# Signs on ScalarE and VectorE, low parts of the probabilities on VectorE, first low part ahead of the sixth head's maximum

## What was changed

ScalarE applies Sign to the gate and to the up projection, VectorE multiplies the two, and Pool's three operations on the signs go. VectorE makes all 16 low parts, Pool none. The first of them stands in VectorE's program between the maxima of head 4 and head 5.

```diff
-        LO_DVE = ((0, 2, 4, 6), (0, 2, 4, 6, NB - 1))
...
         # Pool
-            pool.wait_ge(u_own_ready, FC0)
-            g.tensor_tensor(out=sgn[:, :, :], in0=g_raw[:, :, 0:P], in1=sgn[:, :, :], op=ALU.mult).then_inc(sgn_step, 1)
-            pool.wait_ge(sgn_step, 1)
-            g.tensor_scalar(sgn[:, :, :], sgn[:, :, :], 0.0, 2.0, ALU.is_ge, ALU.mult).then_inc(sgn_step, 1)
-            pool.wait_ge(sgn_step, 2)
-            g.tensor_scalar(sgn[:, :, :], sgn[:, :, :], -1.0, None, ALU.add).then_inc(sgn_ready, 1)
...
-            for u in range(2):
-                for t in range(NB):
-                    if t not in LO_DVE[u]:
-                        pool.wait_ge(exp_ready if u == 0 else hi_dve, NB * u + t + 1 if u == 0 else t + 1)
-                        g.tensor_tensor(out=P_lo[:, t, :], in0=E[:, t, :], in1=P_hi[:, t, :].bitcast(fp32),
-                                        op=ALU.subtract).then_inc(lo_pool, 1)
         # TensorE, output_tile(u, t)
-                pe.wait_ge(*lo_of(u, t))
+                pe.wait_ge(lo_dve, NB * u + t + 1)
         # ScalarE
             gate_abs(2)
+            af(sgn[:, :, :], g_raw[:, :, 0:P], ACT.Sign).then_inc(sgn_g_ready, 1)
...
-                af(sgn[:, c, :], up_tile(c, 0)[:, 0:P], ACT.Copy).then_inc(u_own_ready, 1)
+                af(sgn_u[:, c, :], up_tile(c, 0)[:, 0:P], ACT.Sign).then_inc(u_own_ready, 1)
         # VectorE
             join_max(4, FC0)
+            dve.wait_ge(sgn_g_ready, 1)
+            dve.wait_ge(u_own_ready, FC0)
+            v.tensor_tensor(sgn[:, :, :], sgn[:, :, :], sgn_u[:, :, :], ALU.mult).then_inc(sgn_ready, 1)
...
             def split_exp(u, t):
-                if hi_by_vector(u, t) or t in LO_DVE[u]:
-                    dve.wait_ge(exp_ready, NB * u + t + 1)
+                dve.wait_ge(exp_ready, NB * u + t + 1)
                 if hi_by_vector(u, t):
                     v.tensor_copy(P_hi[:, t, :], E[:, t, :]).then_inc(hi_dve, 1)
-                if t in LO_DVE[u]:
-                    if hi_by_vector(u, t):
-                        dve.wait_ge(hi_dve, t + 1)
-                    v.tensor_tensor(P_lo[:, t, :], E[:, t, :], P_hi[:, t, :].bitcast(fp32), ALU.subtract).then_inc(lo_dve, 1)
+                    dve.wait_ge(hi_dve, t + 1)
+                v.tensor_tensor(P_lo[:, t, :], E[:, t, :], P_hi[:, t, :].bitcast(fp32), ALU.subtract).then_inc(lo_dve, 1)
...
             for hd in range(HH + 1):
                 head_max(hd)
+            split_exp(0, 0)
             head_max(HH + 1)
-            for t in range(NB):
+            for t in range(1, NB):
                 split_exp(0, t)
-                if 1 <= t <= 2:
+                if t <= 2:
                     head_max(HH + 1 + t)
```

More of the change, by code:

```diff
@@ L75, in xattn_ffn_two_layers @@
         amax, qs = sb("amax", [P, 5, 8]), sb("qs", [P, 5, 6])
-        sgn, o_own = sb("sgn", [P, FC0, P]), sb("o_own", [P, FC0, P])
+        sgn, sgn_u, o_own = sb("sgn", [P, FC0, P]), sb("sgn_u", [P, FC0, P]), sb("o_own", [P, FC0, P])
         A = sb("A", [D, NH, C])
@@ L147, in xattn_ffn_two_layers @@
             sem("gq_dve"), sem("gq_act"), sem("gabs_ready"), sem("sig_ready"), sem("uq_ready"), sem("pq_dve"), sem("pq_act"))
-        p_ready, sgn_step, sgn_ready, o_ready, down_ps = (sem("p_ready"), sem("sgn_step"), sem("sgn_ready"),
+        p_ready, sgn_g_ready, sgn_ready, o_ready, down_ps = (sem("p_ready"), sem("sgn_g_ready"), sem("sgn_ready"),
                                                           sem("o_ready"), sem("down_ps"))
@@ L154, in xattn_ffn_two_layers @@
         max_ps, max_ready, mrow_ps, mrow_ready = sem("max_ps"), sem("max_ready"), sem("mrow_ps"), sem("mrow_ready")
-        st_ps, exp_ready, hi_dve, lo_dve, lo_pool, pv_ps = (sem("st_ps"), sem("exp_ready"), sem("hi_dve"), sem("lo_dve"),
-                                                            sem("lo_pool"), sem("pv_ps"))
+        st_ps, exp_ready, hi_dve, lo_dve, pv_ps = (sem("st_ps"), sem("exp_ready"), sem("hi_dve"), sem("lo_dve"),
+                                                            sem("pv_ps"))
         out_ready, y_ps = sem("out_ready"), sem("y_ps")
@@ L183, in xattn_ffn_two_layers @@
                 "row of maxima": 1, "expert layer norm": 14}
-        def lo_of(u, t):
-            if t in LO_DVE[u]:
-                return lo_dve, len(LO_DVE[0]) * u + LO_DVE[u].index(t) + 1
-            return lo_pool, (NB - len(LO_DVE[0])) * u + t // 2 + 1
         def hi_by_vector(u, t):
```

## The program it belongs to

```
# layer 0, feed-forward in integers
h    = act_qdq(layernorm(x))
up   = act_qdq(h @ dequant(w_up).T);  gate = act_qdq(h @ dequant(w_gate).T)
gate = act_qdq(gate * fixed_qdq_u16(sigmoid(gate)))
x    = x + act_qdq(gate * up) @ dequant(w_down).T
# layer 1, cross attention, 8 heads, 1024 context tokens of width 96
sim  = q @ k.T * SCALE;  attn = softmax(1.5 * sim - 0.5 * mean(sim))
x    = x + concat(attn @ v) @ Wout + bout
# layer 1, mixture of 8 experts, two for each token
```

## Where the time went without the edit

| | before |
|---|---|
| median of 3 runs (lowest to highest) | 129.18 us (128.92 to 130.59) |
| the profiled execution: its time, and its span on the slowest core | 128.19 us, 125.8 us |
| spans of the eight cores | 124.1 to 125.8 us |
| mean granted TensorE clock of the cores | 0.946 to 0.973 |
| busy: TensorE, VectorE, ScalarE, Pool | 111.3 (88%), 79.9 (64%), 62.1 (49%), 39.9 us (32%) |
| Pool, `P_lo` of 128x512, 7 of them | 9.0 us, mean 1281 ns |
| VectorE, `P_lo` of 128x512, 9 of them | 7.4 us, mean 825 ns |

### One profiled run, no edit

The page is one execution under the profiler, slowest core; times in us unless marked ns, Lnnn a source line. Parts: engine busy times, 40 slices in busy tenths (PEclk is TensorE's granted clock), DMA queues, the critical chain, the costliest instruction groups (busy, mean ns, idle before and its releaser), DMA issues.

```text
span 125.8 us, 1970 instructions; the slowest of 8 cores (124.1 to 125.8 us)
## 1 busy us (share of the span) xinstructions
PE 111.3 (88%) x735; PEld 96.0 (76%) x735; DVE 79.9 (64%) x214; ACT 62.1 (49%) x127; POOL 39.9 (32%) x49
## 2 busy tenths in 40 slices
PE   6949899479999999995879995999999989899992
PEld 6946599369988899895757663777778759799991
DVE  5149285999899989899735939452554377352211
ACT  4004508470348699994005268238535550666560
POOL 3033567494049400059234405204444201010000
PEclk9999999958999999999999997569999999999999
DMA  2899999991000000000000000000000000000000
GB/s 54 165 310 355 292 349 318 344 346 68 5 0 0 3 0 0 5 0 0 0 0 0 3 0 5 0 0 0 0 0 0 0 0 5 0 0 0 0 0 21
DMA packets 1560, 8.32 MB, mean 66 GB/s; under 512 B 176, under 2 KB 560, under 8 KB 1168
## 3 DMA queue, kind: packets, MB, share of 16 engines
q1 hardware_dynamic: 1296, 7.76, 18.9%
q10 hardware_dynamic: 256, 0.46, 1.9%
HBM read 8.15 MB, written 0.07 MB: 65 GB/s over the span
## 4 chain that ended last, share of the span: by engine, by line
PE 57%; DVE 22%; DMA 7%; issue 5%; ACT 4%; POOL 3%; ACTq 0%; DVEq 0%
DMA ctxT<-ctxT_dram 7%; PE ps L327 7%; PE ps L600 6%; PE ps L608 6%; DVE max_cols L1029 5%; PE ps L539 4%; PE ps L541 3%; PE ps L540 3%; DVE act L960 3%; PE ps L530 3%; PE ps L531 2%; PE ps L532 2%; PE ps L496 2%; POOL rstd L233 2%; PE ps L351 2%
## 5 line engine op out<-in xcount | busy, mean ns | idle before, releaser
L327 PE MATMUL ps<-ones 128*128 128x128 f32 x276 | 35.7, 290 | 1.2 <-POOL minus_half L224 1.2
L327 PEld LDWEIGHTS ps<-ones 128*128 128x128 f32 x276 | 34.7, 206 | 2.2 <-POOL minus_half L224 1.2
L759 ACT ACTIVATE E<-ps 128x512 f32<-128x512 f32 x16 | 9.7, 605 | 11.6 <-PE ps L532 10.7
L314 POOL TENSOR_TENSOR P_lo<-E,P_hi 128x512 fp32r<-128x512 f32 x7 | 9.0, 1281 | 18.2 <-ACT P_hi L761 13.4
L1029 DVE TENSOR_REDUCE max_cols<-ps 128x1 fp32r<-128x1024 f32 x8 | 9.4, 1216 | 6.7 <-PE ps L496 6.7
L233 POOL TENSOR_TENSOR rstd<-var_eps,minus_half 128x4 f32<-128x4 f32 (+1 forms) x6 | 5.3, 878 | 21.7 <-DVE var_eps L800 21.6
L776 ACT ACTIVATE hid<-ps,small 128x128 f32<-128x128 f32 x32 | 9.1, 368 | 4.4 <-PE ps L600 4.4
L1041 DVE TENSOR_TENSOR P_lo<-E,P_hi 128x512 fp32r<-128x512 f32 x9 | 7.4, 825 | 3.8 <-ACT P_hi L761 3.7
L600 PE MATMUL ps<-x4T,w 128*128 128x128 f32 x64 | 8.7, 279 | 0.4 <-ACT x4T L769 0.4
L600 PEld LDWEIGHTS ps<-x4T,w 128*128 128x128 f32 x64 | 7.8, 192 | 0.7 <-ACT x4T L769 0.6
L1100 DVE SCALAR_TENSOR_TENSOR xs<-ps,gates,xs 128x128 f32<-128x128 f32 x8 | 2.8, 351 | 8.6 <-PE ps L608 8.6
(11 more groups left out here) (189 smaller groups left out, 225.8 us busy)
## 6 DMA issues: line engine op xcount, KB each, us to landing
w<-w_dram SPq DMA_DIRECT2D x2, 2048.0 KB, 23.4
watt<-watt_dram SPq DMA_DIRECT2D x1, 1792.0 KB, 14.2
wf<-wf_dram SPq DMA_DIRECT2D x1, 576.0 KB, 9.1
xs<-x_dram SPq DMA_DIRECT2D x2, 256.0 KB, 7.2
ctxT<-ctxT_dram ACTq DMA_DIRECT2D x1, 384.0 KB, 8.4
ctx<-ctx_dram SPq DMA_DIRECT2D x1, 384.0 KB, 14.7
small<-small_dram SPq DMA_DIRECT2D x1, 152.0 KB, 14.0
small<-small_dram ACTq DMA_DIRECT2D x1, 65.0 KB, 6.3
```

Source lines behind the costliest of these rows:

```text
L314: g.tensor_tensor(out=P_lo[:, t, :], in0=E[:, t, :], in1=P_hi[:, t, :].bitcast(fp32), op=ALU.subtract).then_inc(lo_pool, 1)
L327: mm(ps[:, bank, 0:P], ones[:, :], ones[:, :], start=True, stop=True)
L759: i = af(E[:, t, :], o, ACT.Exp, scale=SM_SCALE)
```

## Timing with the edit

The edit saved 2.9% of the run time.

| | before | changed |
|---|---|---|
| median of 6 runs (lowest to highest) | 129.05 us (128.18 to 130.68) | 125.27 us (124.53 to 126.65) |
| ratio, 95% interval | | 0.971 (0.962 to 0.980) |
| profiled execution: time, span of the slowest core | 128.19, 125.8 us | 124.8, 122.9 us |

What follows compares the result with a forecast made beforehand. TensorE was taken to bound the kernel in attention. Attention's terms (idle time 1.44 us, slow clock about 2.5, new waits 0.4 against) gave -3.5 us, signs -0.2: 129.2 - 3.7 = 125.5 us, range 124.5 to 127.4.

Steps and rivals of the forecast that it cites:

- The idle time: Attention, ahead of the first output tile: TensorE's wait of 1.44 us for VectorE's first low part would be removed.
- The clock: Attention, 79 to 84 us: if idle time lowers TensorE's clock to 1.2 GHz, about 2.5 us is won.
- the slow stretch goes too: Attention, after the first output tile's start: 5.5 us at half speed would vanish, about 2.5 us.
- one alternative for the whole kernel: Clock falls in attention all the same: only about 1.5 us won, 127.7 us; chance a fifth.
- The new waits: Attention's first half: VectorE's 8 low parts and 3 maxima take 9.1 us, nearly TensorE's pace; 0.4 us charged.
- With the low part first and Pool gone: Attention: first low part runs from about 75.3 to 76.0 us, so the first output tile follows without wait.
- The signs: Sign work moved to ScalarE and VectorE, ahead of attention: net gain of 0.2 us.
- The last product: Stage of the signs: free of Pool, it would end near 58.6 us in place of 59.2.
- ScalarE's new pass: Stage of the signs: one added 384-wide pass on ScalarE, which has no slack there, estimated at 0.42 us.
- VectorE's multiplication: Stage of the signs: 0.5 us by size, partly filling a wait, so costing 0.35 us.
- further table load: ScalarE, part of the strongest way to slower: Sign would need a table load, +1 us.
- the way to slower: Sign's table load (+1 us) and VectorE pacing attention's second half (+2.1) against 1.4 saved: 130.9 us; slower 0.04.

## Looking back

### Why the prediction was right in its sum, and where a step missed

The time was forecast at 125.5 us (3.7 us less) and measured at 125.27 us, with a ratio of 0.971 (0.962 to 0.980). The main cause is the order on VectorE: the first low part of the probabilities no longer stands behind the sixth head's maximum, where it ended so late that TensorE idled 1.44 us, and within that idle time its clock fell to 1.2 GHz. With that one operation moved in the kernel before, and nothing else, the kernel took 125.22 us where before took 130.33 us on the same chip (ratio 0.959, 0.943 to 0.975). Attention took 33.3 us on all eight cores, where before it took 37.5 to 38.0 us on the seven whose clock had fallen for 6.8 us.

- **The idle time: 1.44 us forecast, 1.7 us found.** With the idle time filled by matmuls that nobody reads, attention took 35.0 us at full clock; with only the first low part moved ahead of the maximum it took 33.3 us. The first output tile started 11.8 us into attention in place of 13.4.
- **The clock: about 2.5 us forecast, 2.8 us found.** The prediction took it that the idle time was what lowered the clock, and read the slow stretch as 5.5 us at half speed, which by itself would give 2.75 us and not the 2.5 it took. The kernel before with the idle time filled by such matmuls shows the cause: nothing was moved, the first output tile started as late, and seven of eight cores kept 2.4 GHz through a stage in which all eight had fallen. Attention went from about 37.8 to 35.0 us. In the kernel before the fall doesn't follow the idle time, as the prediction told it, but begins within it, 0.2 to 1.2 us after TensorE has stopped. On TensorE's clock the Trainium skill says, in "TensorE: Matmul & The Clock Gate", section "A second HAM failure mode: psum-queue depth-cycling", that frequent short idle times between groups of matmuls can make the clock go back and forth. The traces agree that a fall doesn't need a long one: it came in the idle time of 1.44 us on eight of eight cores, and behind one of 0.43 us on one of five.
- **The step that missed: "the slow stretch goes too".** It went on most cores, not on all. On 5 of 16 cores of the changed kernel, over two profiled executions, the clock still fell, about 10 to 10.5 us into attention, ahead of the place where the idle time had been, and attention took 34.6 to 36.4 us there in place of 33.4. The forecast had this as one alternative for the whole kernel, 127.7 us with a chance of a fifth (by its own terms 1.44 - 0.4 + 0.2 = 1.2 us would be won, and it would be 128.0); what happened is a mixture by core. In the six executions the slowest core had, in four, the mean clock of a core that falls for 6.8 us, 0.958 or 0.959; in the profiled one it was a core that opened attention late, at 66.0 us, and kept its clock there. In the first profile a core that kept its clock in both stages gained 37.8 - 33.4 = 4.4 us in attention and 0.4 in the stage of the signs, 4.8 in all; one that fell for 6.8 us both before and after gained 1.5 + 0.4 = 1.9. The kernel gained 3.8. The forecast of 3.7 lies between, as it set the gain of a core too low, by 1.1 us, and left the falls out; that the two nearly cancel is luck.
- **The new waits: 0.4 us forecast, 0.1 us found.** VectorE's nine microseconds of low parts and maxima in the first half do nearly fill TensorE's time, but TensorE only sees waits of its weight load of 0.3 us, mostly hidden: attention takes 33.4 us with all low parts on VectorE, and 33.3 us with seven of them given back to Pool and the order and the signs kept (125.12 us).
- **Pool's absence and the order were taken as one cause; each gives most of the gain alone, and they don't add.** "With the low part first and Pool gone" named both. The order alone gives all of it, since the first low part then ends before Pool's first begins. With the old order kept and the low parts taken off Pool, the kernel took 125.92 us (ratio 0.974, 0.964 to 0.984): the first low part took 0.7 us in place of 1.68 beside Pool's, TensorE idled 0.43 us in place of 1.44, and attention took 34.0 us on the four of eight cores that kept their clock, a gain of 3.8 of the 4.4 us that the whole change brings there. The Trainium skill, "SBUF — State Buffer", section "SBUF: two separate sides", has VectorE and GpSimd take turns at a shared pair of ports, the loser waiting for the winner's whole instruction. For the low parts the trace agrees to 0.13 us: Pool's began first, at 76.31 us, and ended at 77.57; VectorE's began at 76.44 and ended at 78.12, 0.55 us behind Pool's, where 0.68 us is what it takes alone. For the last product it doesn't: in the kernel before it began at 57.77 us, 1.00 us behind a pass of Pool on the signs that ran until 59.14, and took 1.44 us in place of 1.22, so it didn't wait for that pass to end.
- **The signs: 0.2 us forecast, 0.39 us found.** Their stage went from 23.81 to 23.42 us on every core that kept its clock, and back to 23.82 us with the signs alone put back on Pool (125.46 us). But on about one core in seven they go with an early fall of 6.8 us, as the paragraph behind this list has it. The last product ended 0.57 us earlier after the second spread maximum (0.6 forecast), free of Pool (1.22 us in place of 1.44) though ScalarE's new pass took 0.51 us (0.42 forecast). The term that was mis-sized is VectorE's multiplication: its 0.56 us hid in the wait for the spread maximum for all but 0.2 us, not 0.35. Sign brought no further table load: there are three before and after.
- The second half did not come to be paced by VectorE, so the way to slower stayed shut.

The early fall comes with the new signs, and it goes by how long before attention the clock had fallen once already, some 25 to 28 us into the span. It came on 9 of the 64 profiled cores of all kernels, and all nine are among the ten where that first fall began 37.3 to 37.8 us before attention opened; on the 35 where this was 37.95 to 39.1 us, and on the 19 without such a first fall, it never came. The new signs open attention 0.4 us earlier, which brought 9 of 23 cores into that narrow range, against 1 of 22 with the old signs. Over all executions, 20 of 144 cores had the mean clock of one that falls for 6.8 us in attention with the new signs, and 0 of 80 with the old ones, the kernel before and two executions of over 135 us left out.

Left open: why the clock falls again on just those cores, and whether the new signs pay. They give 0.4 us on every core and take 3 us on some, and the runs can't rank the changed kernel (ratio 0.962 to 0.980) against the kernel before with only the first low part moved (0.943 to 0.975): the intervals overlap.

### What to carry to other kernels

Before moving work between engines, look at what stands ahead of the operation that the bounding engine waits for: here one operation moved ahead of another in its queue gave the whole gain in attention, 4.4 us on a core that then kept its clock. Taking the low parts off Pool gave 3.8 us of the same gain with the old order, and cost 0.1 us with the new one, so ask of two remedies for one wait what each gives alone. Count an idle time of TensorE with what its clock loses behind it: 1.44 us idle cost 2.8 us more. When all cores must finish, estimate the gain for a core that keeps its clock and for one that doesn't, and how many there will be of each: in four of six executions the slowest core was, by its mean clock, one that had fallen.

### What the runs showed of the hardware

- The falls of the clock that end inside the span came in two lengths, about 3.4 and about 6.8 us at 1.2 GHz. In attention they cost 0.6 to 1.6 us and 2.3 to 3.0 us.
- One idle time of 0.43 us, with the short ones around it, was followed by a fall on one of the five cores that reached it at full clock; within one of 1.44 us it fell on all eight cores, 0.2 to 1.2 us after it had begun.
- A Sign of 128x384 by ScalarE took 0.51 us and one of 128x128 from PSUM as long as the Copy that it replaced (0.3 us). On Pool the three passes that they stand for, a product and two scalar operations of 128x384, took 1.88, 2.37 and 1.18 us.
- Cores differ by over 2 us before any of this: the first matmul on loaded data started 7.4 to 10.0 us into the span before and 7.4 to 9.9 us after the change.
